# Feed-forward staggered by one tile more, its weights loaded during the attention, projection and norm in one stage

## The chip, the cores and the metric

One core of one Trainium2 chip runs the kernel. The metric is the device time of one execution in microseconds (us). A core has five engines that run their own instruction streams and wait for one another through semaphores: TensorE (PE in the profile; its weight loads are PEld), VectorE (DVE), ScalarE (ACT), GpSimd (POOL) and SyncE (SP, which issues the DMAs here). SBUF holds tiles of 128 partitions; TensorE writes to PSUM, eight banks, of which one holds 128 x 512 float32. The tiles of PSUM have names that end in `_ps`.

## What is computed

One decoder layer on x of shape (4, 256, 256), so 1024 tokens of 256 features, in float32:

```python
x = x + attn(layernorm(x))            # gated delta rule, 32 heads, its own stage
x = x + xattn(layernorm(x), ctx)      # cross-attention, 16 heads of 16 over 4*1601 keys
x = x + ffn(layernorm(x))

def xattn(x, cond):                   # q, k, v and the probabilities are quantised
    ...
    out = attn_probs @ v              # (1024, 256)
    return out @ Wp + bp              # the "projection"

def ffn(x):
    h = silu(x @ w_gate) * (x @ w_up)     # (1024, 1024)
    h = keep_2_largest_of_each_4(abs(h)) * h
    return h @ w_down
```

## The kernel before, in words

The program is written engine by engine: each stage is a `Block` in which every engine has its own list of instructions with waits on semaphores, in the order in which the code is written, and between two blocks all engines meet at a barrier. Tiles are 128 tokens, so there are NT = 8 of them. The stages are: norm and gates, delta rule (to about 1278 us of the span), queries, keys and values (to about 1471), attention (`phase_attention`, to about 2552), and `phase_project_and_feed`, which is three blocks: projection, norm, feed-forward.

**Attention.** A unit is one head and one token tile, 128 in all. For each unit TensorE forms the scores twice (`a_ps` for VectorE's maximum, `e_ps` for ScalarE's exponential into `prob`), SP issues three DMA transposes per unit (`turn`, `prob` to `pT`), and TensorE multiplies `pT` by the values (`weigh`, into `o_ps`) eight steps behind. SP's queue begins with the load of the second head's keys, K1, and then holds these 384 transposes and 14 reloads of K0 and K1.

**Projection.** SP loads `wp` (256 KB) and `bp` (128 KB). Per tile, TensorE transposes the attention's output (`turn`, `at_ps`), ScalarE scales it into `attT`, TensorE multiplies by `wp` (`project`, `y_ps`), VectorE adds to `x_sb`, after it has added `bp` to every tile. TensorE and VectorE wait for `wp_in` first.

**Norm** (class `Norm`). VectorE takes statistics of all eight tiles, ScalarE the square root, VectorE normalises, TensorE transposes (`ln_tr`), ScalarE copies into `xn3T`. At the start of this block SP issues the loads of `wg`, `wu`, `wd` (1 MB each).

**Feed-forward.** For tile t: TensorE's `expand(t)` gives gate (`g_ps`) and up (`u_ps`), ScalarE makes `sg` (Silu), VectorE multiplies `sg` by `u_ps` to `h` (`multiply`), ScalarE takes `a = Abs(h)` (`size`), VectorE finds the two largest of each four and zeroes the others in `h` (`choose`: `ge`, `wins`, and four operations on `h`), TensorE transposes `h` (`turn`, `h_ps`), ScalarE copies to `hT` (`keep_turned`), TensorE multiplies by `wd` (`contract`, `d_ps`), VectorE adds to `x_sb` (`add`) and SP writes the tile out. `g_ps` and `u_ps` are single (two halves of 512 columns each), `h`, `sg`, `a`, `hT` and `d_ps` are double. The order on TensorE is

```python
expand(0)
for t in range(NT):
    if t + 1 < NT:
        expand(t + 1)
    turn(t)
    contract(t)
```

ScalarE runs gate(t+1), size(t+1), keep_turned(t); VectorE runs choose(t), multiply(t+1), add(t-1).

Of the kernel before, what the change touches and what calls it, by code (L numbers as in the profile page):

```python
# [17 lines left out]
P = 128  # L18
B, S, D = 4, 256, 256
NT = B * S // P  # L20
# [1241 lines left out]

CTX = 1601
# [550 lines left out]
def phase_attention(nc, sem, consts, Q3T, sq_all, Vq, K0, k0_in, k_dram, att):  # L1814
# [4 lines left out]
    with ExitStack() as ctx:  # L1819
# [91 lines left out]
        def _(sp):  # L1911
# [14 lines left out]
            load_head(sp, K[1], k_dram, 1, head_in[1])  # L1926
            sp.wait_ge(const_ready, 1)
# [187 lines left out]
F = 1024  # L2115
FC = F // P
FH = F // 512
# [3 lines left out]
def phase_project_and_feed(nc, sem, x_sb, consts, att, sv_col, dram):  # L2121

    with ExitStack() as ctx:
# [4 lines left out]
        wp = sb("wp", [P, KD, D])  # L2128
        bp = sb("bp", [P, D])
        attT = [sb(f"attT{i}", [P, KD, P]) for i in range(2)]  # L2130
        wp_in, at_full, attT_ready = sem("wp_in"), sem("p_at_full"), sem("attT_ready")
        bp_added = sem("bp_added")
        y_full, y_step = sem("y_full"), sem("y_step")
        with ExitStack() as inner:
            at_ps = [inner.enter_context(nc.psum_tensor(f"at_ps{i}", [P, 2 * KD, P], F32)) for i in range(2)]
# [53 lines left out]

        xnT = sb("xn3T", [P, KD, TOK])  # L2190
        wg, wu = sb("wg", [P, KD, F]), sb("wu", [P, KD, F])
        wd = sb("wd", [P, FC, D])
        wg_in, wu_in, wd_in, xnT_done = sem("wg_in"), sem("wu_in"), sem("wd_in"), sem("xn3T_done")
        with ExitStack() as inner:
            norm = Norm(nc, inner, sem, "ln3", x_sb, ident)
            block = inner.enter_context(nc.Block())

            @block.sync
            def _(sp):
                sp.dma_start(wg[:], dram["w_gate"].rearrange("(k p) n -> p k n", p=P)).then_inc(wg_in, 16)  # L2200
                sp.dma_start(wu[:], dram["w_up"].rearrange("(k p) n -> p k n", p=P)).then_inc(wu_in, 16)
                sp.dma_start(wd[:], dram["w_down"].rearrange("(k p) n -> p k n", p=P)).then_inc(wd_in, 16)

            @block.tensor
            def _(pe):
                norm.tensor(pe)

            @block.scalar
            def _(act):
                norm.scalar(act, xnT)  # L2210

            @block.vector
            def _(dve):
                norm.vector(dve)
# [28 lines left out]
        def _(pe):  # L2243
# [4 lines left out]
            def expand(t):  # L2248
                for w, ps, full, read in ((wg, g_ps, g_full, sg_ready), (wu, u_ps, u_full, h_ready)):
                    for f in range(FH):  # L2250
                        if t > 0:
                            pe.wait_ge(read, FH * (t - 1) + f + 1)
                        for k in range(KD):
                            last = nc.tensor.matmul(ps[f][:], xnT[:, k, t * P:(t + 1) * P],  # L2254
                                                    w[:, k, f * 512:(f + 1) * 512], start=(k == 0), stop=(k == KD - 1))
                        last.then_inc(full, 1)
# [20 lines left out]
            expand(0)  # L2277
            for t in range(NT):
                if t + 1 < NT:
                    expand(t + 1)  # L2280
                turn(t)
                contract(t)

        @block.scalar
        def _(act):
# [22 lines left out]
            for t in range(NT):  # L2308
                if t + 1 < NT:
                    gate(t + 1)  # L2310
                    size(t + 1)
                keep_turned(t)

        @block.vector
        def _(dve):
# [44 lines left out]
            for t in range(NT):  # L2360
                choose(t)
                if t + 1 < NT:
                    multiply(t + 1)
                if t > 0:
                    add(t - 1)
# [3 lines left out]
def rest_of_layer(nc, sem, x_sb, consts, early, taken, dram):  # L2369

    with ExitStack() as ctx:
# [4 lines left out]
        sv_col = sb("sv_col", [P, KD])  # L2376
        with ExitStack() as attn:
# [14 lines left out]
            phase_attention(nc, sem, consts, Q3T, sq_all, Vq, K0, k0_in, k_dram, att)  # L2392
        phase_project_and_feed(nc, sem, x_sb, consts, att, sv_col, dram)
# [60 lines left out]
```

## Time and profile before

| | |
|---|---|
| Time of the runs | 2703.42 us median of 3 (2701.25 to 2709.82) |
| Profiled execution, its own time | 2704.27 us |
| Its span, first to last instruction | 2702.5 us |
| Mean granted TensorE clock | 0.979 |
| Busy in the span | PE 91%, PEld 62%, DVE 81%, ACT 71%, POOL 24% |

The span is what the trace covers; the profiled execution's own time is 1.77 us longer. Shares over the whole span mix stages with different limits, so a stage is read by its own stretch. Engine names and line numbers are those of the code above. Square brackets at the end of a row give the idle time before the instruction and what ended it; `issue` is a wait for which the profile shows no releaser.

### The profile page before, as it was taken

To read this page: it belongs to the slowest core of one execution; us is meant where nothing else is said; L and a number is where in the kernel's file an instruction comes from. 1 tells how busy PE (TensorE), PEld (TensorE's weight loads), DVE (VectorE), ACT (ScalarE), POOL (GpSimd) and SP (SyncE) were. 2 spreads that over 40 slices of the span, in tenths; PEclk is the share of its full clock that TensorE was granted. 3 is DMA by queue.
4 is the path that set the end of the run, shared out by engine and by line. 5 is a ranking of instruction groups with operands and counts; after the bars stand their busy time and mean duration, and the time that the engine had idled before them with its cause. 6 is when DMAs were issued, how large, how long until landed. Compare 5 with 4: busy or idle time off the path is not lost. (4 is left out here: it accounts for less than half of the span.)

```text
span 2702.5 us, 57236 instructions
## 1 busy us (share of the span) xinstructions
PE 2459.4 (91%) x21361; PEld 1675.6 (62%) x21552; DVE 2198.8 (81%) x4491; ACT 1924.6 (71%) x4347; POOL 656.7 (24%) x965
## 2 busy tenths in 40 slices
PE   5899999999999999998896999999999999999777
PEld 3788887888888887887552444444444444444444
DVE  5577777776777777766798999999999999999666
ACT  4566555565566555553686999999999999999722
POOL 2445544344445444342264000000000000000000
PEclk8999999999999999999997999999999999999889
DMA  2011111000001111000253999999999999999610
GB/s 54 15 23 24 24 25 25 21 23 13 22 22 24 24 25 25 21 11 16 71 127 71 193 199 203 200 203 201 200 198 198 198 200 202 199 198 202 144 51 12
DMA packets 926283, 263.88 MB, mean 98 GB/s; under 512 B 882484, under 2 KB 920120, under 8 KB 925240
## 3 DMA queue, kind: packets, MB, share of 16 engines
q1 hardware_dynamic: 926008, 260.21, 47.2%
q8 instruction: 173, 2.83, 0.4%
q14 instruction: 102, 0.84, 0.1%
HBM read 43.72 MB, written 15.08 MB: 22 GB/s over the span
## 5 line engine op out<-in xcount | busy, mean ns | idle before, releaser
L2054 DVE TENSOR_REDUCE gmax<-a_ps 128x1 f32<-128x512 f32 (+1 forms) x1664 | 1003.6, 662 | 11.4 <-PE a_ps L1946 5.3
L2024 ACT ACTIVATE prob<-e_ps,bias,sq_all 128x1024 int16<-128x1024 f32 (+1 forms) x896 | 981.3, 1096 | 37.5 <-PE e_ps L1956 37.1
L1956 PE MATMUL e_ps<-K,Q3T 128*128 128x512 bf16 (+1 forms) x1601 | 483.3, 374 | 88.3 <-ACT prob L2024 59.3
L1946 PE MATMUL a_ps<-K,Q3T 128*128 128x512 bf16 (+1 forms) x1536 | 510.4, 373 | 18.6 <-DVE ln L2083 15.9
L919 DVE SCALAR_TENSOR_TENSOR conv<-raw,cw,conv 128x1024 f32<-128x1024 f32 x192 | 283.7, 1479 | 58.7 <-ACT conv L745 56.8
L1956 PEld LDWEIGHTS e_ps<-K,Q3T 128*128 128x128 bf16 x1664 | 125.9, 97 | 287.4 <-ACT prob L2024 236.0
L1972 PEld LDWEIGHTS o_ps<-Vq,pT 128*128 128x128 f16 (+1 forms) x6528 | 227.4, 96 | 90.9 <-DMA pT<-prob 14.5
L1946 PEld LDWEIGHTS a_ps<-K,Q3T 128*128 128x128 bf16 x1664 | 151.5, 97 | 158.5 <-DVE gmax L2054 37.5
L437 PE MATMUL pj<-xnT,wk 128*128 128x512 f32 x512 | 237.8, 604 | 1.1 <-PEq L75 0.9
L1972 PE MATMUL o_ps<-Vq,pT 128*128 128x16 bf16 (+1 forms) x6528 | 232.5, 170 | 6.8 <-DMA pT<-prob 5.6
L744 ACT COPY raw<-pj 128x512 f32<-128x512 f32 x128 | 74.8, 584 | 212.1 <-PE pj L437 212.1
L2024 ACT ACTIVATION_READ_ACCUMULATOR prob<-e_ps,bias,sq_all 128x1 f32 x896 | 167.1, 186 | 0.0
L437 PEld LDWEIGHTS pj<-xnT,wk 128*128 128x128 f32 x512 | 94.1, 191 | 93.2 <-issue 86.7
L1180 POOL TENSOR_TENSOR AT<-E,consts 128x512 f32<-128x512 f32 x64 | 111.0, 1734 | 135.2 <-DVE x_sb L1044 135.2
L448 PE MATMUL pj<-wk,xnT 128*128 128x256 f32 x512 | 124.4, 386 | 0.0
L1221 POOL TENSOR_TENSOR lane_w<-lane_w,lane_t 128x15 f32<-128x15 f32 (+7 forms) x240 | 102.4, 427 | 39.9 <-DVE T L981 22.2
L755 ACT ACTIVATE sz<-pj 128x512 f32<-128x512 f32 x64 | 38.0, 593 | 102.6 <-PE pj L448 102.6
L1215 POOL TENSOR_TENSOR lane_t<-lane_w,lane_n 128x15 f32<-128x15 f32 (+7 forms) x240 | 101.4, 423 | 25.1 <-DMA lane_n<-lane_n_dram 5.4
L1044 DVE SCALAR_TENSOR_TENSOR x_sb<-ob,rr,x_sb 128x256 f32<-128x256 f32 x256 | 105.7, 474 | 1.7 <-PE ob L600 1.7
L1229 POOL TENSOR_TENSOR R<-T,last_e 128x512 f32<-128x512 f32 x32 | 32.6, 1039 | 294.1 <-DVE T L981 294.1
L957 DVE TENSOR_SCALAR X<-bank 128x128 f32<-128x128 f32 x64 | 18.7, 292 | 99.3 <-PE bank L508 99.3
L448 PEld LDWEIGHTS pj<-wk,xnT 128*128 128x128 f32 x512 | 92.2, 190 | 11.7
(254 smaller groups left out, 4526.2 us busy)
## 6 DMA issues: line engine op xcount, KB each, us to landing
wk<-in_L_attn_W_qkvz SPq DMA_DIRECT2D x16, 768.0 KB, 4.4
K<-k_parts SPq DMA_DIRECT2D x16, 600.4 KB, 6.9
k_parts<-k3T SPq DMA_DIRECT2D x25, 384.0 KB, 4.1
cx<-in_ctx SPq DMA_DIRECT2D x25, 256.0 KB, 4.1
pT<-prob SPq DMA_TRANSPOSE x384, 3.9
wo<-in_L_attn_W_out SPq DMA_DIRECT2D x16, 256.0 KB, 2.7
lane_n_dram<-NT SPq DMA_DIRECT2D x256, 8.0 KB, 1.5
lane_n<-lane_n_dram SPq DMA_DIRECT2D x16, 128.0 KB, 2.0
```

Source lines behind the costliest of these rows:

```text
L437: last = nc.tensor.matmul(ps[:], wk[par][:, k, col:col + P], xnT[:, k, hf * 512:(hf + 1) * 512], start=(k == 0), stop=(k == KD - 1))
L448: last = nc.tensor.matmul(ps[:, b * HV * P:(b + 1) * HV * P], xnT[:, k, toks(c, b0 + b)], wk[par][:, k, 2 * P + HV * P:WCOLS], start=(k == ...
L919: nc.vector.scalar_tensor_tensor(conv[tile][:], raw[tile % 2][:, :, tap:tap + S], cw[par][:, tile, tap:tap + 1], conv[tile][:], ALU.mult, ...
L1044: last = nc.vector.scalar_tensor_tensor(rows, ob[b // 2][:, b % 2, :], rr[g][:, b:b + 1], rows, ALU.mult, ALU.add)
L1180: nc.gpsimd.tensor_tensor(AT[g][:], E[par][g][:], consts[:, C_LE:C_LE + P].unsqueeze(1).broadcast_to([P, B, P]), ALU.mult).then_inc(pool_s ...
L1215: nc.gpsimd.tensor_tensor(product, lane_w[:, 0:r, j:j + 1].broadcast_to([P, r, t]), lane_n[:, j:j + 1, r:SUB].broadcast_to([P, r, t]), ALU ...
L1221: last = nc.gpsimd.tensor_tensor(lane_w[:, 0:r, r:SUB], lane_w[:, 0:r, r:SUB], product, ALU.subtract)
L1946: nc.tensor.matmul(a_ps[(i % UNITS + k) % ARING][:, 0:ga(k).stop - ga(k).start], Q3T[:, which(j, i), t * P:(t + 1) * P], K[hp][:, ga(k)], ...
L1956: last = nc.tensor.matmul(e_ps[(i + k) % 2][:, s - lo:e - lo], Q3T[:, which(j, i), t * P:(t + 1) * P], K[hp][:, s:e], start=True, stop=True)
L1972: last = nc.tensor.matmul(o_ps[:, 0:HD], pT[parity(i)][0:keys, c, :].bitcast(F16), Vq[0:keys, which(j, i), c, :], start=(c == 0), stop=(c ...
L2024: nc.scalar.activation(prob[parity(i)][:, ge(k)], e_ps[(i + k) % 2][:, 0:ge(k).stop - ge(k).start], ACT.Exp, bias=bias[parity(i)][:, 0:1], ...
L2054: nc.vector.tensor_reduce(gmax[parity(i)][:, k:k + 1], a_ps[(i % UNITS + k) % ARING][:, 0:ga(k).stop - ga(k).start], AX_X, ALU.max).then_i ...
```

## The change

The weights `wp`, `bp`, `wg` and `wu` are tiles of the whole rest of the layer, and SP loads them in the attention, behind K1 and ahead of the transposes. `wd` is loaded at the start of the projection. The norm moves into the projection's block. In the feed-forward TensorE and ScalarE take the second half of a tile one tile later, and gate and up are issued apart; VectorE's `add` comes one tile later.

```diff
@@ phase_attention, SP @@
             load_head(sp, K[1], k_dram, 1, head_in[1])
+            wp, bp, wg, wu = weights
+            wp_in, wg_in, wu_in = loaded
+            sp.dma_start(wp[:], dram["Wp"].rearrange("(k p) n -> p k n", p=P)).then_inc(wp_in, 16)
+            sp.dma_start(bp[:], dram["bp"].partition_broadcast(P)).then_inc(wp_in, 16)
+            sp.dma_start(wg[:], dram["w_gate"].rearrange("(k p) n -> p k n", p=P)).then_inc(wg_in, 16)
+            sp.dma_start(wu[:], dram["w_up"].rearrange("(k p) n -> p k n", p=P)).then_inc(wu_in, 16)
             sp.wait_ge(const_ready, 1)
@@ phase_project_and_feed, projection @@
+            norm = Norm(nc, inner, sem, "ln3", x_sb, ident)
             @block.sync
             def _(sp):
-                sp.dma_start(wp[:], dram["Wp"].rearrange("(k p) n -> p k n", p=P)).then_inc(wp_in, 16)
-                sp.dma_start(bp[:], dram["bp"].partition_broadcast(P)).then_inc(wp_in, 16)
+                sp.dma_start(wd[:], dram["w_down"].rearrange("(k p) n -> p k n", p=P)).then_inc(wd_in, 16)
...
                     project(t)
+                norm.tensor(pe)
...
                     last.then_inc(attT_ready, 1)
+                norm.scalar(act, xnT)
...
-        with ExitStack() as inner:
-            norm = Norm(nc, inner, sem, "ln3", x_sb, ident)
-            block = inner.enter_context(nc.Block())
-            @block.sync
-            def _(sp):
-                sp.dma_start(wg[:], dram["w_gate"].rearrange("(k p) n -> p k n", p=P)).then_inc(wg_in, 16)
-                sp.dma_start(wu[:], dram["w_up"].rearrange("(k p) n -> p k n", p=P)).then_inc(wu_in, 16)
-                sp.dma_start(wd[:], dram["w_down"].rearrange("(k p) n -> p k n", p=P)).then_inc(wd_in, 16)
...
+                dve.wait_ge(y_step, NT)
                 norm.vector(dve)
@@ feed-forward, TensorE @@
-            expand(0)
-            for t in range(NT):
+            gate(0)
+            up(0)
+            for t in range(NT + 1):
                 if t + 1 < NT:
-                    expand(t + 1)
-                turn(t)
-                contract(t)
+                    gate(t + 1)
+                if t > 0:
+                    turn(t - 1)
+                if t + 1 < NT:
+                    up(t + 1)
+                if t > 0:
+                    contract(t - 1)
@@ feed-forward, ScalarE @@
             gate(0)
             size(0)
-            for t in range(NT):
+            for t in range(NT + 1):
                 if t + 1 < NT:
                     gate(t + 1)
+                if t > 0:
+                    keep_turned(t - 1)
+                if t + 1 < NT:
                     size(t + 1)
-                keep_turned(t)
@@ feed-forward, VectorE @@
                 if t + 1 < NT:
                     multiply(t + 1)
-                if t > 0:
-                    add(t - 1)
+                if t > 1:
+                    add(t - 2)
+            add(NT - 2)
             add(NT - 1)
```

On TensorE, in the middle of the feed-forward, one turn of the loop stood so before. `h0` and `hT0` belong to tile t, the products `g_ps` and `u_ps` to tile t+1, and the numbers behind `_ps` are halves or buffers.

```order
L2254 MATMUL g_ps0<-wg,xn3T 128x512 x2
L2254 MATMUL g_ps1<-wg,xn3T 128x512 x2
L2254 MATMUL u_ps0<-wu,xn3T 128x512 x2
L2254 MATMUL u_ps1<-wu,xn3T 128x512 x2
L2265 MATMUL h_ps0<-consts,h0 128x128 x4
L2265 MATMUL h_ps1<-consts,h0 128x128 x4
L2273 MATMUL d_ps0<-wd,hT0 128x256 x8
```

And so now, where `h0` and `hT0` belong to the tile two ahead of which `g_ps` and `u_ps` are formed.

```order
L2241 MATMUL g_ps0<-wg,xn3T 128x512 x2
L2241 MATMUL g_ps1<-wg,xn3T 128x512 x2
L2258 MATMUL h_ps0<-consts,h0 128x128 x4
L2258 MATMUL h_ps1<-consts,h0 128x128 x4
L2241 MATMUL u_ps0<-wu,xn3T 128x512 x2
L2241 MATMUL u_ps1<-wu,xn3T 128x512 x2
L2266 MATMUL d_ps0<-wd,hT0 128x256 x8
```

The transposes `h_ps` have moved ahead of the product `u_ps`, which now stands between them and `d_ps`, and both serve a tile that is one older.

On ScalarE one turn of the same loop stood so before (`sg1`, `a1` and `h1` of tile t+1, `hT0` of tile t).

```order
L2291 ACTIVATE sg1<-g_ps0 128x512
L2291 ACTIVATE sg1<-g_ps1 128x512
L2297 ACTIVATE a1<-h1 128x1024
L2304 COPY hT0<-h_ps0 128x512
L2304 COPY hT0<-h_ps1 128x512
```

Now `hT1` is of tile t-1, and its copies stand ahead of the Abs of tile t+1.

```order
L2289 ACTIVATE sg1<-g_ps0 128x512
L2289 ACTIVATE sg1<-g_ps1 128x512
L2302 COPY hT1<-h_ps0 128x512
L2302 COPY hT1<-h_ps1 128x512
L2295 ACTIVATE a1<-h1 128x1024
```

On SP's queue the attention began so, from the last load of the stage ahead of it (K0) to the transposes of the first two units.

```order
L1811 DMA K0<-k_parts 48x6404
L1501 UNCONDITIONAL_BRANCH
L1910 UNCONDITIONAL_BRANCH
L1811 DMA K1<-k_parts 48x6404
L1917 DMA_TRANSPOSE pT0<-prob0 128x16x128 x3
L1917 DMA_TRANSPOSE pT1<-prob1 128x16x128 x3
```

It now begins so.

```order
L1814 DMA K1<-k_parts 48x6404
L1932 DMA wp<-in_L0_xattn_Wp 128x2x256
L1933 DMA bp<-in_L0_xattn_bp 128x256
L1934 DMA wg<-in_L0_ffn_w_gate 128x2x1024
L1935 DMA wu<-in_L0_ffn_w_up 128x2x1024
L1920 DMA_TRANSPOSE pT0<-prob0 128x16x128 x3
L1920 DMA_TRANSPOSE pT1<-prob1 128x16x128 x3
```

Four loads stand between K1 and the first transpose.

## Rows read from the trace of the kernel before

**Rows 1.** Busy time by engine, attention: PE, PEld, DVE, ACT, POOL, clock, DMA share, GB/s.

```profile
1490.00:2540.00 1050.00, 957.72 (x9915) 503.21 (x10105) 1026.65 (x2142) 1012.53 (x2025) 0.00 (x0) 1.00 1.01 199
```

**Rows 2.** Timeline of TensorE, one tile of the feed-forward: start, duration, instruction, idle before.

```profile
2607.56 3.60 PE L2254 MATMUL g_ps<-wg,xn3T 128*128 128x512 f32 x8
...
2614.43 1.04 PE L2265 MATMUL h_ps<-consts,h 128*128 128x128 f32 x8
2617.48 3.72 PE L2273 MATMUL d_ps<-wd,hT 128*128 128x256 f32 x16 [2.01 <-ACT hT L2304]
2621.03 1.45 PE L2254 MATMUL g_ps<-wg,xn3T 128*128 128x512 f32 x3
```

**Rows 3.** Timeline of VectorE, feed-forward: the first tile, and two multiplies later.

```profile
2589.26 0.69 DVE L2325 TENSOR_TENSOR h<-sg,u_ps 128x512 f32<-128x512 f32 x1 [1.03 <-PE u_ps L2254]
2591.07 1.56 DVE L2336 TENSOR_TENSOR ge<-a 128x768 f32<-128x768 f32 x1 [1.12 <-ACT a L2297]
...
2599.23 1.27 DVE L2325 TENSOR_TENSOR h<-sg,u_ps 128x512 f32<-128x512 f32 x2
2601.62 1.53 DVE L2336 TENSOR_TENSOR ge<-a 128x768 f32<-128x768 f32 x1 [1.12 <-ACT a L2297]
...
2626.44 0.69 DVE L2325 TENSOR_TENSOR h<-sg,u_ps 128x512 f32<-128x512 f32 x1 [1.66 <-issue]
2628.16 0.69 DVE L2325 TENSOR_TENSOR h<-sg,u_ps 128x512 f32<-128x512 f32 x1 [1.03 <-PE u_ps L2254]
```

**Rows 4.** Timeline of ScalarE and TensorE, start of the projection.

```profile
2553.01 0.62 ACT L2176 ACTIVATE attT<-at_ps,sv_col 128x128 f32<-128x128 f32 x2 [7.59 <-PE at_ps L2150]
...
2555.76 0.69 PE L2150 MATMUL at_ps<-consts,att 128*128 128x128 f32 x2 [2.79 <-DMA bp<-in_L_xattn_bp]
2556.24 1.92 PE L2158 MATMUL y_ps<-wp,attT 128*128 128x256 f32 x4
```

**Rows 5.** Busy time in single microseconds; the third number from the end is the clock.

```profile
2561.00:2562.00 1.00, 1.00 (x7) 0.87 (x6) 0.06 (x1) 0.38 (x2) 0.00 (x0) 0.95 0.00 0
...
2585.00:2586.00 1.00, 1.00 (x4) 0.40 (x3) 0.00 (x0) 0.25 (x1) 0.00 (x0) 1.00 0.00 0
...
2690.00:2691.00 1.00, 0.00 (x0) 0.00 (x0) 1.00 (x3) 0.00 (x0) 0.00 (x0) 0.91 0.00 0
```

**Rows 6.** Timeline of TensorE and ScalarE, end of the norm and start of the feed-forward.

```profile
2572.70 3.82 PE L1333 MATMUL ln_tr<-consts,ln_xn 128*128 128x128 f32 x16 [5.54 <-DVE ln_xn L1312]
...
2576.56 0.58 ACT L1323 COPY xn3T<-ln_tr 128x512 f32<-128x512 f32 x1 [0.27 <-PE ln_tr L1333]
...
2579.13 6.58 PE L2254 MATMUL g_ps<-wg,xn3T 128*128 128x512 f32 x8 [2.61 <-DMA wd<-in_L_ffn_w_down]
```

**Rows 7.** Timeline of VectorE, start of the norm.

```profile
2568.00 2.71 DVE L1302 BATCH_NORM_STATS2 ln_stats<-x_sb 128x6 f32<-128x256 f32 x8 [0.32 <-PEq L2134]
```

**Rows 8.** Timeline of TensorE, the last tile of the feed-forward.

```profile
2692.15 1.97 PE L2265 MATMUL h_ps<-consts,h 128*128 128x128 f32 x8 [3.60 <-DVE h L2352]
2694.80 5.10 PE L2273 MATMUL d_ps<-wd,hT 128*128 128x256 f32 x16 [0.68 <-ACT hT L2304]
```

**Rows 9.** Timeline of SP and TensorE, start of the attention.

```profile
1477.28 0.31 SPq L1811 DMA_DIRECT2D K<-k_parts  x1
...
1485.20 1.69 SPq L1917 DMA_TRANSPOSE pT<-prob  x1
...
1492.67 0.55 PE L1972 MATMUL o_ps<-Vq,pT 128*128 128x16 bf16 x16
```

**Rows 10.** Waits, 1550 to 1570 us, around a reload of K: total us, times, longest.

```profile
PEld o_ps L1972 <- DMA pT<-prob: 1.1, 1, 1.1
```

**Rows 11.** DMA issues of the whole span: count, size of one, median us from issue to landing.

```profile
K<-k_parts SPq DMA_DIRECT2D x16, 600.4 KB, 6.9
...
pT<-prob SPq DMA_TRANSPOSE x384, 3.9
...
wd<-in_L_ffn_w_down SPq DMA_DIRECT2D x1, 1024.0 KB, 10.1
```

More of the change, by code:

```diff
@@ L1260, in _ @@
             each_head(body)
+F = 1024
+FC = F // P
+FH = F // 512
 CTX = 1601
@@ L1811, in load_head, with phase_attention @@
     sp.dma_start(K[0:KR], k_dram[h * KR:(h + 1) * KR, :]).then_inc(done, 16)
-def phase_attention(nc, sem, consts, Q3T, sq_all, Vq, K0, k0_in, k_dram, att):
+def phase_attention(nc, sem, consts, Q3T, sq_all, Vq, K0, k0_in, weights, loaded, k_dram, att, dram):
     with ExitStack() as ctx:
@@ L2112, in _, with phase_project_and_feed @@
             nc.vector.tensor_tensor(heads, heads, total[:].unsqueeze(3).broadcast_to([P, NH, NT, HD]), ALU.mult)
-F = 1024
-FC = F // P
-FH = F // 512
 GRP = 4
-def phase_project_and_feed(nc, sem, x_sb, consts, att, sv_col, dram):
+def phase_project_and_feed(nc, sem, x_sb, consts, att, sv_col, weights, loaded, dram):
     with ExitStack() as ctx:
@@ L2127, in phase_project_and_feed @@
         ident = consts[:, C_IDENT:C_IDENT + P]
-        wp = sb("wp", [P, KD, D])
-        bp = sb("bp", [P, D])
+        wp, bp, wg, wu = weights
+        wp_in, wg_in, wu_in = loaded
+        wd = sb("wd", [P, FC, D])
+        wd_in = sem("wd_in")
         attT = [sb(f"attT{i}", [P, KD, P]) for i in range(2)]
-        wp_in, at_full, attT_ready = sem("wp_in"), sem("p_at_full"), sem("attT_ready")
+        at_full, attT_ready = sem("p_at_full"), sem("attT_ready")
         bp_added = sem("bp_added")
         y_full, y_step = sem("y_full"), sem("y_step")
+        xnT = sb("xn3T", [P, KD, TOK])
         with ExitStack() as inner:
+            norm = Norm(nc, inner, sem, "ln3", x_sb, ident)
             at_ps = [inner.enter_context(nc.psum_tensor(f"at_ps{i}", [P, 2 * KD, P], F32)) for i in range(2)]
@@ L2188, in _ @@
                     nc.vector.tensor_tensor(x_sb[:, t, :], x_sb[:, t, :], y_ps[t % 2][:, 0:D], ALU.add).then_inc(y_step, 1)
[L2190 to L2193, printed above, removed]
-        with ExitStack() as inner:
-            norm = Norm(nc, inner, sem, "ln3", x_sb, ident)
-            block = inner.enter_context(nc.Block())
-            @block.sync
-            def _(sp):
-                sp.dma_start(wg[:], dram["w_gate"].rearrange("(k p) n -> p k n", p=P)).then_inc(wg_in, 16)
-                sp.dma_start(wu[:], dram["w_up"].rearrange("(k p) n -> p k n", p=P)).then_inc(wu_in, 16)
-                sp.dma_start(wd[:], dram["w_down"].rearrange("(k p) n -> p k n", p=P)).then_inc(wd_in, 16)
[L2204 to L2213, printed above, removed]
+                dve.wait_ge(y_step, NT)
                 norm.vector(dve)
@@ L2246, in _, with expand, gate, up @@
             pe.wait_ge(wd_in, 16)
-            def expand(t):
-                for w, ps, full, read in ((wg, g_ps, g_full, sg_ready), (wu, u_ps, u_full, h_ready)):
-                    for f in range(FH):
-                        if t > 0:
[L2252 to L2256, printed above, removed]
+            def expand(t, w, ps, full, read):
+                for f in range(FH):
+                    if t > 0:
+                        pe.wait_ge(read, FH * (t - 1) + f + 1)
+                    for k in range(KD):
+                        last = nc.tensor.matmul(ps[f][:], xnT[:, k, t * P:(t + 1) * P],
+                                                w[:, k, f * 512:(f + 1) * 512], start=(k == 0), stop=(k == KD - 1))
+                    last.then_inc(full, 1)
+            def gate(t):
+                expand(t, wg, g_ps, g_full, sg_ready)
+            def up(t):
+                expand(t, wu, u_ps, u_full, h_ready)
             def turn(t):
@@ L2376, in rest_of_layer @@
         sv_col = sb("sv_col", [P, KD])
+        weights = sb("wp", [P, KD, D]), sb("bp", [P, D]), sb("wg", [P, KD, F]), sb("wu", [P, KD, F])
+        loaded = tuple(sem(n) for n in ("wp_in", "wg_in", "wu_in"))
         with ExitStack() as attn:
@@ L2391, in rest_of_layer @@
                 phase_keys_values(nc, sem, consts, Vq, K0, wkv, bkv, cx, wkv_in, cx_in, k0_in, sv_col, k_dram, dram)
-            phase_attention(nc, sem, consts, Q3T, sq_all, Vq, K0, k0_in, k_dram, att)
-        phase_project_and_feed(nc, sem, x_sb, consts, att, sv_col, dram)
+            phase_attention(nc, sem, consts, Q3T, sq_all, Vq, K0, k0_in, weights, loaded, k_dram, att, dram)
+        phase_project_and_feed(nc, sem, x_sb, consts, att, sv_col, weights, loaded, dram)
 _INS = ["x", "ctx_2048", "L0_attn_W_qkvz", "L0_attn_W_ba", "L0_attn_conv_weight", "L0_attn_A_log", "L0_attn_dt_bias",
```

2 lines of the change are left out of this document (1 added, 1 removed).

## The prediction, made before the changed kernel ran

> **What bounds the kernel now.** I read the busy time of the stages first, then the waits in the stage that the change rewrites, then its timeline row by row. The attention takes most of the span and is full: from 1490 to 2540 us VectorE, ScalarE and the DMA are busy nearly all the time [rows 1]. Time lost there is not made up, and the edit only adds transfers at its start. What can be won lies behind it, from 2552 us to the end.
>
> In the feed-forward TensorE sets the pace: one tile takes from 2607.56 to 2621.03, 13.47 us [rows 2]. Of this it stands 2.01 us before d_ps (contract), waiting for ScalarE's copies hT [rows 2]; its own work per tile is 11.46 us. VectorE waits as well, 1.66 and 1.03 us per tile for u_ps [rows 3], so it needs at most 13.47 - 1.66 - 1.03 = 10.78. The first tile shows VectorE's loop with no wait for TensorE in it: from one choose (2591.07) to the next (2601.62) are 10.55 us, of which 1.12 is the wait for ScalarE's Abs and the rest choose (8.2) and two multiplies [rows 3]. Whichever of the two engines is slower once contract no longer waits sets the new pace.
>
> **The change, part by part.** The profiled execution took 2704.27 us (span 2702.5); the sum is made against that, and the median of the runs lies 0.85 lower.
>
> *a. Projection's weights.* Before, the second turn starts at 2555.76 after 2.79 us of waiting for bp, and the first y_ps at 2556.24 [rows 4]. With wp and bp long loaded only the first attT is needed, ready at 2553.01 + 0.62 = 2553.63 [rows 4]: y_ps starts at about 2553.7. **-2.5.** VectorE's additions of bp move forward by more and stay ahead.
>
> *b. Clock in the projection.* The granted clock is low (1.2 GHz) until about 2561, where the row shows 0.95: 5.2 us after TensorE's restart at 2555.76 and 4.7 after y_ps. In the feed-forward it was up at 2585, 5.9 us after 2579.13 [rows 4 to 6]. Without the wait TensorE works on from its first turn (0.69 us, ending just before 2553.01), 1.4 us ahead of y_ps instead of 0.5. At 5.2 to 5.9 us the rise comes 3.8 to 4.5 us after y_ps, and half of what the low stretch loses is won: **-0.3**, bounds -0.1 and -0.5.
>
> *c. One block boundary less.* VectorE stands 0.32 us at the boundary before the statistics [rows 7]; in one stage a semaphore wait is left. **-0.3.** The norm has the same instructions; its table load stays ahead of the wait for the variance, under the last additions.
>
> *d. Feed-forward's weights.* ScalarE ends the last xn3T copy at 2576.56 + 0.58 = 2577.14, but g_ps starts at 2579.13, where its wait of 2.61 us ends with wd's landing [rows 6]. Now wg and wu come in the attention, and wd is issued some 20 us ahead, at the projection's start. What is left is the boundary, 0.3 us: start at 2577.4. **-1.7.**
>
> *e. Clock in the first tile.* TensorE's transposes end at 2572.70 + 3.82 = 2576.52 [rows 6]; the gap to g_ps falls from 2.6 to 0.9 us. In the tail a gap of 0.68 us lies between two bursts [rows 8]. I take it that a gap so short does not start the climb anew. Then 5.2 to 5.9 us of work and the gap after 2572.70 bring the rise 1.4 to 2.1 us after g_ps starts, instead of 5.9, and each us at the low level costs half: **-2.1**, bounds 0 (the gap counts) and -2.9 (up at once).
>
> *f. The stagger.* TensorE goes gate(t+1), turn(t-1), up(t+1), contract(t-1). The tile that is turned was chosen a tile earlier, and ScalarE copies hT while up runs, so the 2.01 us is covered by up's 3.4. TensorE's period becomes 11.46, VectorE's 10.55 to 10.78. TensorE is slower, but it starts ahead: count from choose(0)'s start, C. Up(0) ends about 1.9 us before C (its second multiply starts at 2589.26 [rows 3]), gate(1) and up(1) take 3.43 each, so up(1) ends at C + 5.0; gate(2) C + 8.4; turn(0), which needs choose(0), C + 9.4; up(2) C + 12.9. VectorE wants up(2)'s second half at C + 10.6 + 8.2 + 0.7 = C + 19.5. TensorE loses 11.46 - 10.6 = 0.86 a tile, 4.3 over five tiles, so up(7) is still 2.3 us ahead: **VectorE sets the pace to the end.** Other queues: ScalarE's Abs(t+1) now stands behind the copies of hT(t-1), which end about 1 us after turn(t-1); turn(5) ends at C + 66.7 and multiply(7) at C + 73.1, so the copies are done 5 us earlier, and would cost their 1.05 us a tile without that lead. Add(t-2) lies in the 1.12 us in which VectorE waits for Abs. Before, choose(7) ended just before 2692.15 [rows 8], so choose(0) to choose(7) took 2692.1 - 8.2 - 2591.1 = 92.8. Now it is 7 x 10.6 = 74.2 (near 10.55, since that row is the loop itself). **-18.6**, bounds -17.3 and -18.9.
>
> *g. Tail.* From choose(7) on all is as before: turn 1.97 after a wait of 3.60, and contract 5.10 at the low clock [rows 8]. Up(7) ends at C + 70.2; contract(5), turn(6), the copies behind Abs(7) and contract(6) follow to C + 79.6; choose(7) ends at C + 82.4. The wait is then 2.8 us. The clock fell just before 2691 [rows 5]. If it stays up, contract takes 3.72 [rows 2] and turn 1.04. **-0.5**, bounds 0 and -2.2.
>
> *h. Four loads more in the attention.* On SP's queue they stand behind K1's load, issued at 1477.28, and ahead of the transposes, of which the first is issued at 1485.20, lands some 3.9 us later and is used at 1492.67 [rows 9, 11]. It has 3.6 us to spare. K1 and the weights are 3,032 KB. In the old place wd, issued last of three loads with 3,072 KB, landed 10.1 us after its issue [rows 11]. Wu's issue falls at about 1479.3, so all has landed by 1489.4, and the first transpose by 1489.4 to 1493.3: at most 0.6 us late. **0**, bounds 0 and +1.1, the longest wait of TensorE for pT behind a K reload [rows 10]. The far bound is K1's own rate, 600.4 KB in 6.9 us [rows 11]: at that the 3,032 KB last 35 us, to 1512, and the first transpose comes 20 us late or more. I take the near end, because wg and wu are the transfers of the old place themselves.
>
> The Trainium skill's page "DMA: Bandwidth & Descriptors", section "Two DMAs through the same engine are not ordered", says that descriptors of one queue on one DMA engine start in order, which speaks against putting weights ahead of transposes. Its section "Bandwidth" gives 6.15 us for 1 MB, by which an estimate for these weights is 15 us and h would be about +4. The landing of wd in the trace bears the faster rate.
>
> Sum: -2.5 - 0.3 - 0.3 - 1.7 - 2.1 - 18.6 - 0.5 + 0 = -26.0. From 2704.27 that is 2678.3, against the median 2677.4: **2677.4 us**.
>
> **Rivals.**
> 1. *TensorE bounds the new loop.* If its lead is used up (waits before turn or contract that I do not see), the period is 11.46: 10.55 + 6 x 11.46 = 79.3, a gain of 13.5 in place of 18.6: 2682.5. For it: TensorE has more work per tile. Against: the lead of 2.3 us.
> 2. *The clock rises no earlier* in the first tile (e is 0): 2679.5.
> 3. *The transposes lose once.* The whole attention waits for its first pieces, 4 to 11 us: 2681 to 2688. It decides from a landing of the weights after 1489. That is what a strict start in order would do here, and what the page's bandwidth makes of it.
> 4. *The stagger brings nothing.* Contract waits again, for something else, and the period stays 13.47. Only a to e are won, 6.9 us: 2696.5, within the noise.
> 5. *Slower.* The DMA of the attention is so full [rows 1] that the backlog of weights is never worked off, and TensorE waits at the pieces for good. At 1.1 us a wait, 24 of the 384 pieces [rows 10, 11] eat the whole gain, and 32 make it 8 us slower: 2712. Against: behind a K reload that wait occurs once and does not repeat.
>
> **How the numbers follow.** A measurement of this kernel can tell about 0.3% (8 us) from no change, so faster means below 2695. Forecast 0.71, rival 1 0.13, rival 2 0.06, rival 3 0.05, rival 4 0.03, rival 5 0.02. All but the last two are faster: 0.95; same 0.03, slower 0.02. The favourable bounds together give -2.5 - 0.5 - 0.3 - 1.7 - 2.9 - 18.9 - 2.2 = -29.0, 2674.4 on the median; the unfavourable ones -2.5 - 0.1 - 0.3 - 1.7 - 0 - 17.3 - 0 + 1.1 = -20.8, 2682.6. I go a little over 1 us beyond both, since the runs before lie up to 2.2 us under their median: 2673 to 2684. That holds the forecast, rivals 1 and 2 and a part of rival 3.
>
> **What the new profile would show.** Right if: no wait for a DMA stands before the first y_ps and g_ps; the waits before d_ps are gone but in the last two tiles; choose starts every 10.5 to 10.8 us, and VectorE waits for Abs alone; the clock is up about 2 us after the first g_ps; the first o_ps comes no later than 15.5 us after K1's issue (15.4 before). Wrong if VectorE waits for u_ps in the late tiles (rival 1), the first o_ps is several us late (rival 3), pT waits return all along the attention (rival 5), or d_ps still waits 2 us per tile (rival 4).

## The result and the profile after

The changed kernel took 2687.66 us (median of 5, 2682.54 to 2689.24), the kernel before beside it 2707.87 (median of 5, 2701.25 to 2714.79): ratio 0.9919, 95% interval 0.9896 to 0.9943, so faster by 15 to 28 us. The profiled execution took 2687.35 us, span 2685.6 (before 2704.27 and 2702.5). That is 9.1 us more than the 2678.3 that the sum gave for it. Its span is 16.9 us shorter, made up of +0.36 up to the first unit of the attention, +5.68 in the attention, and -22.94 behind it, where the sum had -26.0.

**Behind the attention.** TensorE and VectorE at the start of the projection (answers [rows 4] and [rows 7]), in the columns of the timeline: start, duration, instruction, idle before.

```profile
2555.76 2.29 DVE L2121 TENSOR_TENSOR att<-att,total 128x2048 f32<-128x2048 f32 x1
...
2558.36 1.09 PE L2159 MATMUL at_ps<-consts,att 128*128 128x128 f32 x4 [3.96 <-PEq L1822]
2559.73 2.08 PE L2167 MATMUL y_ps<-wp,attT 128*128 128x256 f32 x4 [0.29 <-ACT attT L2186]
...
2570.98 0.42 DVE L2199 TENSOR_TENSOR x_sb<-x_sb,y_ps 128x256 f32<-128x256 f32 x1 [0.56 <-PE y_ps L2167]
2571.43 2.71 DVE L1305 BATCH_NORM_STATS2 ln_stats<-x_sb 128x6 f32<-128x256 f32 x8
```

The wait for bp is gone: from the attention's end (2555.76 + 2.29) to the first y_ps are 1.68 us, where they were 4.23 (from 2552.01 to 2556.24). The statistics follow the last addition with no idle time.

End of the norm and start of the feed-forward on TensorE and ScalarE (answers [rows 6]).

```profile
2576.12 3.82 PE L1336 MATMUL ln_tr<-consts,ln_xn 128*128 128x128 f32 x16 [5.25 <-DVE ln_xn L1315]
...
2579.98 0.59 ACT L1326 COPY xn3T<-ln_tr 128x512 f32<-128x512 f32 x1 [0.27 <-PE ln_tr L1336]
...
2581.02 5.83 PE L2241 MATMUL g_ps<-wg,xn3T 128*128 128x512 f32 x8 [1.08 <-PEq L2143]
```

The wait for wd is gone; the block boundary (PEq) remains. But TensorE idles 5.25 us ahead of the transposes, and the eight g_ps take 5.83 us, where they take 3.60 at full clock. Single microseconds show it (answers [rows 5]; the third number from the end is the granted clock):

```profile
2575.00:2576.00 1.00, 0.00 (x0) 0.00 (x0) 0.87 (x4) 0.06 (x1) 0.00 (x0) 0.56 0.00 0
...
2585.00:2586.00 1.00, 1.00 (x3) 0.36 (x2) 0.00 (x0) 0.41 (x1) 0.00 (x0) 0.82 0.00 0
...
2674.00:2675.00 1.00, 0.01 (x1) 0.01 (x1) 1.00 (x3) 0.00 (x0) 0.00 (x0) 0.56 0.00 0
```

The clock goes to its low level (1.2 GHz) at about 2575.1, while TensorE idles, comes back only at about 2585.4, 4.3 us into g_ps, and falls again at 2674, while TensorE waits for the last choose.

VectorE's choose in the loop (its first instruction; tiles 0, 1, 6 and 7; answers [rows 3]):

```profile
2592.20 1.55 DVE L2336 TENSOR_TENSOR ge<-a 128x768 f32<-128x768 f32 x1 [1.12 <-ACT a L2295]
...
2602.79 1.60 DVE L2336 TENSOR_TENSOR ge<-a 128x768 f32<-128x768 f32 x1 [1.12 <-ACT a L2295]
...
2656.01 1.63 DVE L2336 TENSOR_TENSOR ge<-a 128x768 f32<-128x768 f32 x1 [0.79 <-ACT a L2295]
...
2666.70 1.54 DVE L2336 TENSOR_TENSOR ge<-a 128x768 f32<-128x768 f32 x1 [0.79 <-ACT a L2295]
```

Seven periods take 74.50 us, 10.64 each, and VectorE waits for Abs alone, as forecast. TensorE goes through a tile without a stop, and waits again only in the last two (answers [rows 2, 8]):

```profile
2622.98 1.04 PE L2258 MATMUL h_ps<-consts,h 128*128 128x128 f32 x8
2623.86 3.60 PE L2241 MATMUL u_ps<-wu,xn3T 128*128 128x512 f32 x8
2627.29 3.62 PE L2266 MATMUL d_ps<-wd,hT 128*128 128x256 f32 x16
...
2667.68 3.72 PE L2266 MATMUL d_ps<-wd,hT 128*128 128x256 f32 x16 [2.15 <-ACT hT L2302]
2674.99 1.97 PE L2258 MATMUL h_ps<-consts,h 128*128 128x128 f32 x8 [3.59 <-DVE h L2352]
2677.63 5.34 PE L2266 MATMUL d_ps<-wd,hT 128*128 128x256 f32 x16 [0.67 <-ACT hT L2302]
```

**In the attention.** Its start is as forecast (answers [rows 9]):

```profile
1477.64 0.31 SPq L1814 DMA_DIRECT2D K<-k_parts  x1
...
1479.45 0.47 SPq L1935 DMA_DIRECT2D wu<-in_L_ffn_w_up  x1
1485.56 10.38 SPq L1920 DMA_TRANSPOSE pT<-prob  x4
...
1493.03 0.55 PE L1981 MATMUL o_ps<-Vq,pT 128*128 128x16 bf16 x16
```

The first multiply by the values (o_ps) comes 15.39 us after K1's issue, as before. In the list of DMA issues wu lands 10.4 us after its issue, so at 1489.85, and the first transpose 6.9 us after its own, so at about 1492.4. In before the first transpose had landed 3.7 us after its issue: it was held up by some 3 us, and the 3.6 us that it had to spare covered this. The four weights had landed 11.85 us after the first of them was issued (1478.00); the estimate of 15 us from the Trainium skill's page "DMA: Bandwidth & Descriptors", section "Bandwidth", did not come true.

Most of the loss lies 420 us later, in two units. Counted from 0, unit 51 takes 11.25 us and unit 59 takes 10.90, where the median unit takes 8.26; in the profiled execution of before they take 8.25 and 9.15. The four unit-long windows of units 47, 49, 50 and 51 (the last three numbers are clock, DMA share, GB/s):

```profile
1870.95:1879.20 8.25, 7.60 (x80) 3.97 (x81) 7.93 (x17) 7.68 (x17) 0.00 (x0) 1.00 0.88 178
1887.46:1895.72 8.26, 7.61 (x80) 4.00 (x81) 8.14 (x18) 8.01 (x17) 0.00 (x0) 1.00 1.19 196
1895.72:1903.97 8.25, 7.51 (x80) 3.83 (x79) 8.13 (x17) 8.00 (x17) 0.00 (x0) 1.00 1.39 205
1903.97:1915.22 11.25, 9.29 (x85) 4.56 (x87) 8.32 (x17) 8.27 (x17) 0.00 (x0) 0.85 0.83 187
```

A unit's transposes alone keep the DMA engines 0.88 of its time. A reload of K, issued at 1890.88, brings the share over 1; the transposes fall behind, and two units later TensorE stands for one (first row below). In the middle of that the clock falls:

```profile
1905.37 0.72 PE L1981 MATMUL o_ps<-Vq,pT 128*128 128x16 bf16 x19 [1.23 <-DMA pT<-prob]
```

```profile
1905.00:1906.00 1.00, 0.64 (x19) 0.61 (x19) 0.00 (x0) 0.31 (x2) 0.00 (x0) 1.00 1.14 259
1906.00:1907.00 1.00, 0.78 (x3) 0.41 (x4) 0.39 (x1) 0.00 (x0) 0.00 (x0) 0.56 1.28 287
1907.00:1908.00 1.00, 1.00 (x3) 0.29 (x2) 0.49 (x3) 0.45 (x1) 0.00 (x0) 0.50 1.27 290
1908.00:1909.00 1.00, 1.00 (x4) 0.36 (x3) 1.00 (x2) 0.84 (x2) 0.00 (x0) 0.50 0.94 212
```

In the profiled execution of before the clock is 1.00 in each of these windows, at the same load of the DMA engines:

```profile
1906.00:1907.00 1.00, 1.00 (x12) 0.49 (x11) 1.00 (x3) 1.00 (x5) 0.00 (x0) 1.00 1.28 286
```

### The profile page after: what moved, and what is told of

Same layout as the page of the kernel before. It is cut to its first block and busy times, and to the rows that moved or that the text cites. A ratio compares the mean times of both kernels' runs of the same rounds, so it can differ in the third digit from the quotient of the medians.

```text
span 2685.6 us, 57225 instructions
## 1 busy us (share of the span) xinstructions
PE 2459.8 (92%) x21361; PEld 1675.8 (62%) x21552; DVE 2196.0 (82%) x4491; ACT 1925.8 (72%) x4347; POOL 661.9 (25%) x965
## 5 line engine op out<-in xcount | busy, mean ns | idle before, releaser
L919 DVE SCALAR_TENSOR_TENSOR conv<-raw,cw,conv 128x1024 f32<-128x1024 f32 x192 | 284.0, 1480 | 58.8 <-ACT conv L745 56.9
L1955 PEld LDWEIGHTS a_ps<-K,Q3T 128*128 128x128 bf16 x1664 | 151.6, 97 | 159.0 <-DVE gmax L2063 37.6
```

The costliest lines, as they stand in the source:

```text
L919: nc.vector.scalar_tensor_tensor(conv[tile][:], raw[tile % 2][:, :, tap:tap + S], cw[par][:, tile, tap:tap + 1], conv[tile][:], ALU.mult, ...
L1955: nc.tensor.matmul(a_ps[(i % UNITS + k) % ARING][:, 0:ga(k).stop - ga(k).start], Q3T[:, which(j, i), t * P:(t + 1) * P], K[hp][:, ga(k)], ...
```

## The experiments

**Theory A:** the loss is the changed kernel's own, by its early loads, or because the attention's buffers lie elsewhere. **Theory B:** either kernel meets it by chance behind a reload of K, and the profiled execution of before happened to meet little. Ratios are to runs of the kernel before on the same chip (medians 2710.76, 2711.11, 2712.43 and 2711.87 in the four sets).

**Each part alone, late loads, and the same again.** The first kernel is before with only the new loops of the feed-forward (the last three pieces of the diff), the second the change without them. The third moves the four loads behind the last transpose:

```diff
-            sp.dma_start(wp[:], dram["Wp"].rearrange("(k p) n -> p k n", p=P)).then_inc(wp_in, 16)
...
             sp.wait_ge(const_ready, 1)
             for j in range(NH // 2):
                 for i in range(UNITS):
...
                         reload(j, 2 * j + 2, 0)
+            sp.dma_start(wp[:], dram["Wp"].rearrange("(k p) n -> p k n", p=P)).then_inc(wp_in, 16)
...
```

> The kernel before with the stagger of the feed-forward alone; the weights are loaded where they were, and projection and norm stay two stages. Both theories: the choose of tile 0 to that of tile 7 falls from 92.8 to 74.5 us as in the changed kernel, the tail gives back 0.3, so 18.0 us less than before, 2689.9 on a base of 2707.9; attention ends in the profile within 1 us of before's 2552.0 by theory A (the weight loads or their buffers cost the attention 5.7 us), anywhere from -3 to +6 by theory B (attention differs from execution to execution by its own lost transposes). The rival that the stagger is worth less without early weights: under 16 us.

> The changed kernel with the old order of the feed-forward: loads in the attention and one stage for projection and norm, no stagger. After the attention both theories expect 2.55 less to the first y_ps, 0.2 more in the projection, 0.3 less at the boundary, 1.5 less before g_ps, 0.8 less in the first tile: -4.9 us from the attention's end to the end. Theory A (the loads or their buffers cost the attention 5.7 us): no faster than before, +0.8 us, the attention ending near 2558 with units 51 and 59 long. Theory B (chance): -4.9 us against the same chip's runs of before, give or take 3, and long units elsewhere or none.

> The changed kernel with its four weight loads issued behind the last transpose of the attention, so that nothing is loaded for later stages while keys and transposes are on their way; the buffers lie where the changed kernel has them. After the attention 22.9 us less than before as in the changed kernel, if wp lands before the first y_ps (else up to 2.5 back). Theory A in the form that the loads disturb the attention: 5.7 us faster than the changed kernel in the same call, the attention ending near 2552. Theory A in the form that the buffers' places do: same as the changed kernel, units 51 and 59 long. Theory B: within 3 us of the changed kernel, and other units long or none.

> The changed kernel once more, nothing altered. Theory A: units 51 and 59 of the attention lose 3 and 2 us again, attention ends near 2558, time about 2687 where before takes 2708. Theory B: the units that wait for a transpose behind a reload of K and then run at a lower granted clock are others, or none; the attention ends anywhere from 2550 to 2560, and the runs spread over 5 to 10 us as those of before do.

Stagger alone: 2686.32 us, ratio 0.9909 (0.9895 to 0.9923). Choose 0 to 7 fell to 74.48 as expected, but 24 us were won, not 18; its profile has 129.5 us behind the attention, 21.0 less than the profiled execution of before, so part of the 24 lies in the base. Its attention, in which no line differs from before, took 1075.8 us without a fall, 3.9 more than in the execution from which I predicted, and ended at 2555.2, where theory A had said within 1 us of 2552.0. Loads alone: 2705.52, 0.9978 (0.9967 to 0.9989), the -5 of theory B; yet units 51 and 59 took 10.8 and 10.7 us, as A said. Late loads: 2687.21, 0.9911 (0.9897 to 0.9926), first y_ps at once, unit 51 long (10.9): the early loads are not the cause. The same again: 2685.46, 0.9906 (0.989 to 0.9922), units 51 and 59 long again (11.6 and 10.8), 127.72 us behind the attention.

**More profiles of both kernels.** Nothing is edited; each run gives one profile.

> The kernel before once more, nothing altered. Theory B (the profiled execution of before was one that happened to lose little in the attention): units 51 and 59 take 10 to 11 us each with the granted clock at 0.5 for 3.4 us behind them, unit 0's bias to the attention's end takes 1076 to 1078 us as in all four kernels that have the changed kernel's buffers, and the time is near 2710. Theory A (the buffers' places in the changed kernel cause it): no fall of the clock in the attention, 1072 to 1076 us, and a time between 2704 and 2708.

> The kernel before a third time, nothing altered, for a second look at the same question. Theory B: at least one of the two looks has clock falls behind units 51 or 59. Theory A: neither has one.

> The kernel before, a fourth look at its attention. So far one of three looks has clock falls behind units 51 and 59, where all four of kernels with the changed kernel's buffers have one or two. Theory A: none again, attention at 1072 to 1076 us. Theory B: falls in about every other look.

> The kernel before, a fifth look. Theory B (a reload of K that takes over 4.2 us, with a 16 KB instruction fetch 10 us behind it, makes unit 51 wait, in either kernel): unit 0's bias to the attention's end between 1072 and 1077 us, over 1075 if a clock fall is in it. Theory A (only the changed kernel's attention is that long): 1072 to 1076, no fall behind unit 51.

> The changed kernel, a third look. Theory A: clock falls behind unit 51 or 59 again, 1077 to 1078 us of attention. Theory B: as in before, about every other look has one; and from the attention's end to the end 127.2 to 127.8 us, as in all four looks so far that have both parts of the change.

> The changed kernel, a fourth look. Theory A: a clock fall behind unit 51 or 59, 1076 to 1078 us of attention, as in its three looks so far. Theory B: sooner or later one without, 1072 to 1075 us; behind the attention 127.2 to 127.8 us either way.

"Attention" is from unit 0's negated maximum to the last multiply's end, "behind" from there to the span's end, "loop" from choose 0 to choose 7; falls are those of the clock in the attention.

| Profiled execution | unit 0 at | attention | falls | behind | loop | span |
|---|---|---|---|---|---|---|
| before, as predicted from | 1480.1 | 1071.9 | 0 | 150.5 | 92.8 | 2702.5 |
| before, 2nd | 1481.6 | 1073.3 | 0 | 154.4 | 96.0 | 2709.3 |
| before, 3rd | 1484.2 | 1076.1 | 2 | 154.7 | 96.0 | 2715.0 |
| before, 4th | 1485.7 | 1074.0 | 0 | 151.6 | 96.1 | 2711.3 |
| before, 5th | 1484.2 | 1073.3 | 0 | 154.4 | 96.0 | 2711.8 |
| changed, 1st | 1480.5 | 1077.6 | 2 | 127.6 | 74.5 | 2685.6 |
| changed, 2nd | 1482.4 | 1078.3 | 2 | 127.7 | 74.6 | 2688.4 |
| changed, 3rd | 1484.5 | 1076.3 | 1 | 127.5 | 74.6 | 2688.3 |
| changed, 4th | 1482.9 | 1074.3 | 0 | 127.5 | 74.6 | 2684.7 |

The execution from which I predicted is the shortest of five in every part. Before does meet the falls (the 3rd profile: o_ps waits, and the clock follows), and the changed kernel has an execution without (the 4th), so A in its strict form is refuted:

```profile
1908.40 0.72 PE L1972 MATMUL o_ps<-Vq,pT 128*128 128x16 bf16 x19 [1.19 <-DMA pT<-prob]
```

```profile
1909.00:1910.00 1.00, 0.95 (x5) 0.48 (x6) 0.52 (x1) 0.00 (x0) 0.00 (x0) 0.84 1.28 287
1910.00:1911.00 1.00, 1.00 (x3) 0.29 (x2) 0.85 (x3) 0.94 (x1) 0.00 (x0) 0.50 1.27 289
```

B's first expectation missed as well: the 2nd profile had no fall in the attention and yet a time of 2711.04, because before loses time *in the feed-forward* too. There, in the old loop, the clock can fall in the middle (the 2nd profile):

```profile
2647.00:2648.00 1.00, 0.11 (x1) 0.11 (x1) 1.00 (x1) 0.84 (x2) 0.00 (x0) 1.00 0.37 126
2648.00:2649.00 1.00, 1.00 (x3) 0.82 (x4) 1.00 (x2) 0.00 (x0) 0.00 (x0) 0.53 0.00 0
2649.00:2650.00 1.00, 1.00 (x4) 0.80 (x3) 0.97 (x3) 0.00 (x0) 0.00 (x0) 0.50 0.00 0
```

TensorE had stood idle from 2646 on, and its work paces that loop: the tile with this fall takes 15.16 us from choose to choose, where the others take 13.47. The clock is low once before, at the second period of the loop: from 2600.3 to 2610.5 in this profile, and from 2598.7 to 2605.5 in the one from which I predicted, and that period takes 16.39 and 14.88 us. Of the 3.2 us between loops of 96.0 and of 92.8, then, 1.7 come from the fall in the middle and 1.5 from the longer low stretch ahead of it. Of the eight profiles with the old loop three took 92.8 and five 96.0 to 96.1, and each had the early low stretch. In the ten profiles of kernels with the stagger the clock never fell between choose 0 and choose 7, and the loop took 74.5 to 74.7 us in every one.

**Buffers alone, and the late loads once more.** The first is before with only the allocation of wp, bp, wg and wu moved:

```diff
         sv_col = sb("sv_col", [P, KD])
+        weights = sb("wp", [P, KD, D]), sb("bp", [P, D]), sb("wg", [P, KD, F]), sb("wu", [P, KD, F])
```

> The kernel before with the buffers of wp, bp, wg and wu set aside ahead of the attention, as the changed kernel has them, and nothing else altered: the loads and stages are those of before. Theory A in its last form (the attention loses more because its own buffers lie elsewhere): unit 51 waits at least 1.3 us for a transpose, the clock falls there, the attention takes 1077 us, and the time is 2 to 5 us over before. Theory B: same time as before within 0.1%, since over many executions before waits there as often.

> The changed kernel with the loads behind the attention's last transpose, a second look. If the early loads had a part in the attention's loss: no fall behind units 51 and 59 in this one, under 1076 us. If not: as the changed kernel in the same call.

Buffers alone: 2713.22 us, ratio 1.0003 (0.9992 to 1.0013), no difference; its profile has one fall, behind unit 58, and an attention of 1074.5. The late loads again: 2685.04, an attention of 1075.7 and one fall behind unit 51, where none was expected if the early loads had a part. Neither shows where the changed kernel would lose more.

**Smaller reloads of K,** to take away what makes the transposes late: three pieces (`RELOADS = 3`), two units apart.

```diff
-                load_head(sp, K[par], k_dram, hh, head_in[par])
+                r = KR // RELOADS
+                sp.dma_start(K[par][n * r:(n + 1) * r],
+                             k_dram[hh * KR + n * r:hh * KR + (n + 1) * r, :]).then_inc(head_in[par], 16)
...
-                    if i == 0 and j > 0:
-                        reload(j - 1, 2 * j + 1, 1)
+                    n = i % NT // 2
+                    if i % 2 == 0 and n < RELOADS:
+                        if i < NT and j > 0:
+                            reload(j - 1, 2 * j + 1, 1, n)
...
```

> The changed kernel with each reload of K in the attention cut into three of 32 rows, behind the transposes of units 0, 2 and 4 of the head instead of all 96 rows behind unit 0. Theory: a reload keeps the DMA engines 3.3 us where a unit's transposes leave 1.3 us of its 8.25 free, so the transposes fall behind and unit 3 after a reload waits; a third of a reload is made good in two units. Then no unit but the last of a head is over 8.4 us, no fall of the clock in the attention, unit 0's bias to the attention's end 1070 us, and 6 to 8 us less than the changed kernel: about 2679. Rival (the waits come from the transposes' own slowness, whoever shares the engines): units 50 to 59 long as before, same time as the changed kernel.

> The kernel before with the same three smaller reloads, so that the change can be measured without the attention's losses, as the difference of this run to the run on the changed kernel. Theory B (typical executions of before lose as much in the attention as the changed kernel does): 6 to 8 us less than before, and the difference between the two kernels with small reloads is the 22.9 us that the changed kernel's trace shows behind the attention. Theory A (only the changed kernel loses there): 0 to 2 us less than before, and a difference of 25 to 27 us.

On the changed kernel 2679.62 us, 0.9887 (0.9872 to 0.9902); on before 2705.52, 0.9983 (0.9974 to 0.9992). The attention takes 1069.3 and 1069.5 us, without a fall, and with no unit over 8.9 us. Waits of TensorE for pT, 1480 to 2545 us (total, times, longest), in before, in the changed kernel and then in that with small reloads:

```profile
PEld o_ps L1972 <- DMA pT<-prob: 13.4, 20, 1.4
```

```profile
PEld o_ps L1981 <- DMA pT<-prob: 16.2, 23, 1.6
```

```profile
PEld o_ps L1986 <- DMA pT<-prob: 1.3, 2, 1.1
```

Units 49 to 51 with small reloads show why: the share goes over 1 in the unit with a third of a reload and back under it in the next.

```profile
1886.28:1894.54 8.26, 7.61 (x80) 3.99 (x81) 8.14 (x18) 8.01 (x17) 0.00 (x0) 1.00 1.16 206
1894.54:1902.80 8.26, 7.52 (x81) 4.00 (x81) 8.14 (x18) 8.01 (x17) 0.00 (x0) 1.00 0.89 203
1902.80:1911.06 8.26, 7.61 (x80) 3.99 (x81) 8.14 (x18) 8.01 (x17) 0.00 (x0) 1.00 1.16 214
```

So the reloads cause the waits, in both kernels, and where the waits are gone no fall is left. The rival of the first expectation is out. The second came out between its theories: 5.6 us were won on before, where B had 6 to 8 and A 0 to 2, and without the waits the change is worth 25.9 us (2705.52 - 2679.62), which is A's 25 to 27 and not B's 22.9. But of the 27.2 us between the spans of the two profiles 3.9 lie ahead of unit 0, where nothing is changed, 0.2 in the attention and 23.1 behind it. That descriptors of one queue start in order on an engine (the Trainium skill, "DMA: Bandwidth & Descriptors", section "Two DMAs through the same engine are not ordered") agrees with this: only a reload's place ahead of the transposes changed, not its bytes.

**TensorE kept at work,** for terms e and g, on top of the small reloads. `spin(n)` issues n such matmuls into `g_ps[0]`; nobody reads the results. In the second of the two runs 10, 7 and 4 are 5, 3 and 2.

```diff
                     project(t)
+                pe.wait_ge(wg_in, 16)
+                for _ in range(10):
+                    nc.tensor.matmul(at_ps[0][:].rearrange("p k d -> p (k d)"), ident, wg[:, 0, 0:512], start=True, stop=True)
                 norm.tensor(pe)
...
+                if t == NT:
+                    spin(7)
                 if t > 0:
                     turn(t - 1)
                 if t + 1 < NT:
                     up(t + 1)
+                if t == NT - 1:
+                    spin(4)
                 if t > 0:
                     contract(t - 1)
```

> The changed kernel with the three smaller reloads of K, and TensorE given work whose result nobody reads, where it idles ahead of the first feed-forward tile (ten matmuls 128x512 before the norm's transposes) and in the last two (four before the last contract but one, seven before the last transposes). Theory (terms e and g missed because the granted clock falls while TensorE waits): at full clock through the norm the first tile takes 9.0 us from g_ps to choose instead of 10.6, and the tail 16.2 instead of 20.2, so 5.6 us less than the smaller reloads alone, near 2674. Rival (the clock granted early is taken back a little later, as in the run with the loads alone, where it fell again for 10 us in the first tiles): the first tile gains 1.6, and the loop from choose 0 to choose 7 is over 75.5 us instead of 74.5; no less than 2677.

> As the run with ten, four and seven matmuls that nobody reads, with five, two and three of them: each takes two passes of 0.44 us, so the larger numbers held the norm's transposes up by 1.8 us and the last transposes by 2. Theory (the clock's fall while TensorE idles is what terms e and g missed): the norm's transposes start as early as without them, the first tile takes 9.0 us from g_ps to choose, the tail 16.3, 122 us from the attention's end to the end instead of 127.2, and 5 us less than the smaller reloads alone, near 2674.5. Rival (less work does not hold the clock): the clock falls in the norm or the tail again, 126 us or more.

With ten, four and seven: 2682.92 us, 0.9886 (0.987 to 0.9903). The clock stayed up and the first tile took 9.0, but each of these matmuls takes two passes (twenty in 8.75 us), and they put off the first g_ps by 1.8 us and the last contract by 3.2: no gain, where 2674 was expected. With half as many: **2672.32 us, 0.986 (0.984 to 0.9881)**, better than both kernels. TensorE in its profile, at the norm and in the tail:

```profile
2565.56 4.03 PE L2183 MATMUL at_ps<-wg,consts 128*128 128x512 f32 x9
2570.55 2.70 PE L1336 MATMUL ln_tr<-consts,ln_xn 128*128 128x128 f32 x16 [0.97 <-DVE ln_xn L1315]
2574.32 3.67 PE L2249 MATMUL g_ps<-wg,xn3T 128*128 128x512 f32 x8 [1.08 <-PEq L2148]
...
2666.20 1.10 PE L2266 MATMUL h_ps<-consts,h 128*128 128x128 f32 x8 [1.01 <-DVE h L2369]
2668.02 3.72 PE L2274 MATMUL d_ps<-wd,hT 128*128 128x256 f32 x16 [0.73 <-ACT hT L2319]
```

Now g_ps takes 3.67 and contract 3.72. First tile, from g_ps to choose 0, 9.03 us (10.62 with the small reloads alone), tail, from choose 7 to the end, 16.39 (20.23; 18.8 to 18.9 three times and 20.3 once in the four profiles of the changed kernel), 121.13 behind the attention (127.24): the theory holds, and the rival (taken back in the loop) does not, with 74.56 for it.

## Why the prediction was wrong

The forecast was 2677.4, the range 2673 to 2684, the time 2687.66. By its own steps, profiled execution against profiled execution:

| Step | forecast | measured |
|---|---|---|
| a, wait for wp and bp | -2.5 | -2.55 |
| b, clock in the projection | -0.3 | +0.23 |
| c, boundary | -0.3 | -0.29 |
| d, wait for wd | -1.7 | -1.54 |
| e, clock in the first tile | -2.1 | -0.76 |
| f, stagger | -18.6 | -18.29 |
| g, tail | -0.5 | +0.26 |
| h, attention | 0, to +1.1 | +5.68 |

The step that failed is **h, together with the base of the sum.** What it weighed, transposes held up at the attention's start, cost nothing, and rival 3 did not come: the weights had landed at 1489.85, nearly as worked out, and the spare time covered the delay of the first transpose. But I let the rest of the attention cost the same in both profiles, after reading a single wait behind a reload [rows 10] as one that does not repeat. The same profile holds 20 waits for pT, 13.4 us in all, and they do not come out alike from one execution to the next: the attention of the five profiles of before spans 4.2 us, and the one used was the lowest. Of the 5.7 us, 1.8 are that profile's distance below the mean of the five (1073.7), 1.0 the distance of the changed kernel's first profile above the mean of its four (1076.6), and 2.9 the difference of the means. The sum's other base, the median of 2703.42, was low too: beside the changed kernel before took 2707.87. Whether the 2.9 belong to the change is **left open**. For it speak two falls in five executions against five in four, and the runs of each part alone, whose attentions are those of before and of the changed kernel, leave it at two in six against seven in five and 2.6 us between the means. Against it speak the overlap of the two, the run with the buffers alone and those with late loads, one for each part that was tried, and the small reloads, which took about as much from both kernels (0.9983 of before; 0.9887 where the changed kernel had 0.9906), though the intervals would leave room for 2.9 us. Why it is units 51 and 59, of all that follow a reload, was not settled either.

**Terms e, g and b were mis-sized,** by 2.6 us together. In e I took a gap of 0.9 us not to count; but the clock had fallen in the longer idle stretch ahead of the norm's transposes, and it came back 9.2 us after they began, which is 4.3 us into g_ps and not 1.4 to 2.1. In g it fell as before. The run with TensorE kept at work shows that idling is the cause: with it the first tile comes to 9.03 and the tail to 16.39. All three vary by themselves as well: in the five profiles of before the first tile takes 10.7 to 11.9 us, the tail 18.6 to 20.3, and the projection, from the first y_ps to the last addition, 10.3 to 11.4, so b's miss (-0.3 against +0.23) is within that.

**Steps a, c, d and f held.** VectorE sets the pace to the end, so rival 1 is out, and the stagger brought what it should (rival 4). Rival 2 is nearest to what happened in the first tile. The waits for pT come back 19 to 25 times in the profiles of either kernel, so the reading that spoke against rival 5 was wrong, but its backlog that is never worked off did not come.

Against the runs the change saves 20.2 us in the first set (2707.87 - 2687.66), 25.3 in the same-again run (2710.76 - 2685.46) and 25.9 with small reloads. The last two are near the -26.0, but not for the reasons in the sum. By the means of the profiles the span falls by 23.2: -0.6 up to unit 0, +2.9 in the attention, and -25.5 behind it (153.1 to 127.6). Some 2.6 of these 25.5 come from a gain that I had not seen: the old loop lost 3.2 us more to a low clock in four of the five profiles than in the one I used, and in the new one the clock never fell.

## What to carry to other kernels

One profiled execution is one draw: before a sum is made against it, ask which stretches of it could have gone otherwise (waits that are there in one period and absent in the next, work that follows idle time of TensorE), and widen the range by what they cost, on the base's side too. A large transfer in a queue that is nearly full was best cut up here, so that each piece is made good before the next. Where TensorE must wait for a few microseconds ahead of work that sets the end, matmuls that nobody reads paid here, as long as they end before that work can start.

## What the runs showed of the hardware

In an attention in which TensorE is busy 0.91 of the time [rows 1] the granted clock fell from 1.00 to 0.50 behind a wait of 1.23 us, and unit 51 took 3.0 us longer (11.25 - 8.25), over twice the wait. The length of the wait does not decide it. The clock also fell behind waits of 0.90 us, in unit 59 of the same profile and in unit 51 with the late loads once more; and no fall came behind 1.65 us in the fourth profile of before, 1.41 us with the stagger alone and 1.38 us in the fourth profile of the changed kernel. What does decide it was not found.

The loop whose pace VectorE sets took 74.5 to 74.7 us in ten profiles, and the clock stayed at 1.00 from choose 0 to choose 7 in all of them; the loop paced by TensorE met a low clock in each of its eight and took 92.8 or 96.0. What a fall would cost the new loop no run shows.
